# Attention prologue in another order: keys of two chunks first, and the first maxima woven between the memory reads

### Which function is being tuned?

```python
x = layernorm(x + attention(x)); x = layernorm(x + ffn(x))      # x: (2, 1024, 256) f32, eps 1e-5

def attention(x):                       # 4 queries x 8 heads of width 8, keys and values 64 wide
    q, k, v = x @ Wq.T, x @ Wk.T, x @ Wv.T
    probs = softmax(einsum('bsqhd,bthd->bqhst', q, k) / sqrt(8))
    a_dot = einsum('bqhst,bthd->bsqhd', probs, v)
    sigma_q = elu(q.reshape(b, s, 4, 64))
    a_mem = (sigma_q @ memory) / (sigma_q @ memory_norm)
    w = sigmoid(memory_weight)
    return a_dot * (1 - w) + a_mem * w

def ffn(x):                             # 256 -> 1024 -> 256, weights made ternary
    wu, wg, wd = (clip(round(W / mean|W|), -1, 1) * mean|W| for W in (W_up, W_gate, W_down))
    return (silu(x @ wu.T) * (x @ wg.T)) @ wd.T
```

### Which lines change?

On SyncE's queue the keys of chunks 0 and 1 are stored first and loaded into `kop`; the stores of the queries and the loads of `qop` follow, with the second query block of chunk 0 behind two loads of `qop`. `pck` gets two halves. TensorE turns both chunks, projects both chunks' keys, then the queries of chunk 0, both V, then the queries of chunk 1. The load of `W_up` moves from the start of ScalarE's queue to behind the copies of V. VectorE computes both batches' scales early; `bound_x` and `spread_bounds` are the two former parts of `scale_keys`. The first six maxima stand ahead of and between the scalings of chunk 0's memory reads, which formerly stood before all maxima; the later maxima move up, and two of them and the turn of step 0's maxima now stand ahead of chunk 2's memory reads. PSUM banks of the two first chunks are other ones.

```diff
+V = 3
+PROJ = ((0, 2), (1, 2), (0, 0), (0, 1), (0, V), (1, V), (1, 0), (1, 1),
+        (2, 2), (2, 0), (2, 1), (2, V), (3, 2), (3, 0), (3, 1), (3, V))
+SPLIT = tuple(cj for cj in PROJ if cj[1] != V)
...
-        pck = sb("pck", [DKV, KPIECES, HALF], FP16)
+        pck = sb("pck", [DKV, 2, KPIECES, HALF], FP16)
...
+            def store_keys(ch):
+
+                sp.wait_ge(rest_done, split_nth(ch, 2))
+                sp.dma_start(kd[ch // 2, ch % 2].rearrange("r f s -> f r s"), pck[:, ch % 2, :, :]).then_inc(pk_out[ch % 2], 16)
+
+            def store_queries(ch, j):
+
+                sp.wait_ge(lo_done, 2 * ch + mid_nth(j))
+                for n in range(2):
+                    dst = qd[ch // 2, ch % 2 * NQ + 2 * j + n].rearrange("a f s -> f a s")
+                    sp.dma_start(dst, pcs[j][DKV * n:DKV * (n + 1), :, :]).then_inc(pc_out[j], 16)
+
+            store_keys(0)
+            store_keys(1)
+            load_kop(0, 0)
+            load_kop(0, 1)
+            store_queries(0, 0)
+            sp.wait_ge(pc_out[0], 32)
+            load_qop(0, 0)
+            load_qop(0, 1)
+            store_queries(0, 1)
+            store_queries(1, 0)
+            store_queries(1, 1)
+            for ch in (2, 3):
                 if ch == 3:
                     move_max(0, 0)
-                for j in JOBS:
-                    if j < 2:
-                        sp.wait_ge(lo_done, 2 * ch + mid_nth(j))
-                        for n in range(2):
-                            dst = qd[b, hs * NQ + 2 * j + n].rearrange("a f s -> f a s")
-                            sp.dma_start(dst, pcs[j][DKV * n:DKV * (n + 1), :, :]).then_inc(pc_out[j], 16)
-                        if j == 0:
-                            load_kop(b, hs)
-                    else:
-                        sp.wait_ge(rest_done, 3 * ch + nth(j))
-                        sp.dma_start(kd[b, hs].rearrange("r f s -> f r s"), pck[:, :, :]).then_inc(pc_out[j], 16)
-                if ch == 0:
-                    sp.wait_ge(pc_out[0], 32)
-                    load_qop(0, 0)
-                if ch == 1:
-                    load_qop(0, 1)
+                store_keys(ch)
+                store_queries(ch, 0)
+                load_kop(1, ch - 2)
+                store_queries(ch, 1)
...
-                if ch == 3:
-                    split_max(0, 0)
                 for j in range(2):
                     pool.wait_ge(mid_done, 2 * ch + mid_nth(j))
                     pool.tensor_tensor(pcs[j][:, 2, :], rest[j][:, :], pcs[j][:, 1, :], ALU.subtract).then_inc(lo_done, 1)
                 if ch == 1:
                     add_mem(0)
                     add_mem(1)
+                if ch == 2:
+                    split_max(0, 0)
                 if ch > 1:
                     add_mem(ch)
 
...
-            act.dma_start(fraw_to(0), f_dram[0]).then_inc(f_in, 16)
...
+            def high(ch, j):
+
+                act.wait_ge(proj_ready, proj_nth(ch, j))
+                if ch in (0, 2):
+                    act.wait_ge(scale_step, 5 * (ch // 2) + 5)
+                if j == 2:
+                    if ch >= 2:
+                        act.wait_ge(pk_out[ch % 2], 16)
+                    nc.scalar.activation(pck[:, ch % 2, 0, :], ps[0:DKV, proj_bank(ch, j), :], ACT.Copy,
+                                         scale=kscale[0:DKV, ch // 2, 1:2].bitcast(F32)).then_inc(hi_done, 1)
+                else:
+                    if ch:
+                        act.wait_ge(pc_out[j], 32 * ch)
+                    nc.scalar.activation(pcs[j][:, 0, :], ps[:, proj_bank(ch, j), :], ACT.Copy,
+                                         scale=kscale[:, ch // 2, 0:1].bitcast(F32)).then_inc(hi_done, 1)
+
+            def middle(ch, j):
+
+                act.wait_ge(rest_done, split_nth(ch, j))
+                nc.scalar.activation(pcs[j][:, 1, :], rest[j][:, :], ACT.Copy).then_inc(mid_done, 1)
+
...
+            copy_x(0)
+            copy_x(1)
+            high(0, 2)
+            high(1, 2)
+            high(0, 0)
+            high(0, 1)
+            middle(0, 0)
+            middle(0, 1)
+            act.wait_ge(mw_in, 16)
+            nc.scalar.activation(w1[:, 1:2], w1[:, 0:1], ACT.Exp, scale=-1.0).then_inc(w_step, 1)
+            copy_v(0)
+            copy_v(1)
+            act.dma_start(fraw_to(0), f_dram[0]).then_inc(f_in, 16)
+            elu_exp(0)
+            for j in range(2):
+                high(1, j)
+                middle(1, j)
+            elu_exp(1)
+            sum_weight(0)
+            for ch in (2, 3):
+                copy_x(ch)
+                high(ch, 2)
+                high(ch, 0)
+                high(ch, 1)
+                middle(ch, 0)
+                middle(ch, 1)
+                copy_v(ch)
+                elu_exp(ch)
+                sum_weight(ch - 1)
...
+            bound_x(0)
+            spread_bounds(0)
+            bound_x(1)
             scale_keys(0)
-            for j in JOBS:
-                take_rest(0, j)
+            spread_bounds(1)
+            take_rest(0, 2)
+            take_rest(1, 2)
+            take_rest(0, 0)
+            take_rest(0, 1)
+            scale_keys(1)
             memory_weight_sigmoid()
             elu(0)
-            for j in JOBS:
-                take_rest(1, j)
+            for k in (0, 1):
+                take_rest(1, k)
+                early_max(k)
             for st in range(TPC):
+                early_max(2 + st)
                 scale_mem(0, st)
             elu(1)
-            early_max(0)
             for st in range(TPC):
-                early_max(1 + st)
+                early_max(6 + st)
                 scale_mem(1, st)
-            for k in (5, 6):
+            for k in (10, 11):
                 early_max(k)
-            scale_keys(1)
-            early_max(7)
             for p, j in enumerate(JOBS):
-                early_max(8 + p)
+                early_max(12 + p)
                 take_rest(2, j)
-            early_max(11)
-            early_max(12)
+            early_max(15)
             elu(2)
-            for st in range(TPC):
-                early_max(13 + st)
-                scale_mem(2, st)
+            early_max(16)
             early_max(17)
             copy_mt(0, 0, 2)
-            early_max(18)
+            for st in range(TPC):
+                early_max(18 + st)
+                scale_mem(2, st)
             for p, j in enumerate(JOBS):
                 take_rest(3, j)
-                early_max(19 + p)
-            early_max(22)
+                if p < 2:
+                    early_max(22 + p)
             elu(3)
-            early_max(23)
             for st in range(TPC):
...
-            for kc in range(KC):
-                turn_x(0, kc)
-            project(0, JOBS[0])
-            for kc in range(KC):
-                turn_x(1, kc)
+            for ch in range(2):
+                for kc in range(KC):
+                    turn_x(ch, kc)
+            project(0, 2)
             turn_bound(0)
-            for j in JOBS[1:]:
-                project(0, j)
+            project(1, 2)
+            project(0, 0)
+            project(0, 1)
+            turn_bound(1)
             project_v(0)
-            for j in JOBS:
-                project(1, j)
             project_v(1)
+            project(1, 0)
+            project(1, 1)
+            pe.wait_ge(rest_done, split_nth(1, 2))
+            pe.wait_ge(v_done, 2)
+            early_scores(0)
+            early_scores(1)
             for st in range(TPC):
+                early_scores(2 + st)
                 read_memory(0, st)
-            pe.wait_ge(mem_scaled, TPC)
-            pe.wait_ge(sig_done, 2)
-            early_scores(0)
             for st in range(TPC):
-                early_scores(1 + st)
+                early_scores(6 + st)
                 read_memory(1, st)
             for kc in range(KC):
-                early_scores(5 + kc)
+                early_scores(10 + kc)
                 turn_x(2, kc)
-            turn_bound(1)
             for p, j in enumerate(JOBS):
-                early_scores(7 + p)
+                early_scores(12 + p)
                 project(2, j)
-            early_scores(10)
+            early_scores(15)
             project_v(2)
-            early_scores(11)
-            early_scores(12)
-            for st in range(TPC):
-                early_scores(13 + st)
-                read_memory(2, st)
+            early_scores(16)
             early_scores(17)
-            for kc in range(KC):
-                turn_x(3, kc)
-            early_scores(18)
             pe.wait_ge(const_ready, CONSTS)
             pe.wait_ge(max_done, 18)
             turn_max(0, 0, 2)
-            project(3, JOBS[0])
-            pe.wait_ge(mt_copied, 1)
-            early_scores(19)
-            for p in (1, 2):
-                project(3, JOBS[p])
-                early_scores(19 + p)
+            for st in range(TPC):
+                if st == 1:
+                    pe.wait_ge(mt_copied, 1)
```

(101 more changed lines are left out.)

### What does the profiler show before the change?

The page is one execution under the profiler, slowest core; times in us unless marked ns, Lnnn a source line. Parts: engine busy times, 40 slices in busy tenths (PEclk is TensorE's granted clock), DMA queues, the critical chain, the costliest instruction groups (busy, mean ns, idle before and its releaser), DMA issues. The chain is left out here.

```text
span 822.4 us, 18177 instructions
## 1 busy us (share of the span) xinstructions
PE 757.6 (92%) x7116; PEld 254.7 (31%) x7116; DVE 718.3 (87%) x873; ACT 646.5 (79%) x1189; POOL 150.5 (18%) x222
## 2 busy tenths in 40 slices
PE   5646979999999999999999999999999999989996
PEld 3422432222222222222222222222222223345554
DVE  2457779999999999999999999999999997765556
ACT  2503259999999999999999999999999998864442
POOL 5311215361000000000000000000000350143444
PEclk9857659999999999999999999999999999999999
DMA  5331340201000000000000000000000000000001
GB/s 174 105 113 29 114 117 32 74 22 74 23 22 23 27 26 26 25 23 22 22 23 22 22 25 26 28 26 25 22 22 24 22 2 3 2 1 0 27 26 51
DMA packets 16893, 30.68 MB, mean 37 GB/s; under 512 B 4456, under 2 KB 12520, under 8 KB 16104
## 3 DMA queue, kind: packets, MB, share of 16 engines
q1 hardware_dynamic: 15688, 23.24, 8.7%
q10 hardware_dynamic: 1120, 6.29, 2.4%
HBM read 22.97 MB, written 5.77 MB: 35 GB/s over the span
## 5 line engine op out<-in xcount | busy, mean ns | idle before, releaser
L668 DVE TENSOR_REDUCE mx<-ps 128x1 f32<-128x1024 f32 x512 | 586.5, 1213 | 16.6 <-PE ps L980 15.9
L545 ACT ACTIVATE prob<-ps 128x512 f32<-128x512 f32 x1024 | 554.7, 597 | 44.4 <-PE ps L1014 31.7
L1028 PE MATMUL ps<-prob,vop 128*32 128x256 f32 x4096 | 327.9, 392 | 10.3 <-ACT acc_sb L534 10.3
L980 PE MATMUL ps<-kop,qop 48*128 48x512 f16 x1024 | 305.3, 392 | 13.5 <-DMA kop<-k_pieces 12.2
L1014 PE MATMUL ps<-qop,kop 51*128 51x512 bf16 x1024 | 312.0, 386 | 1.4 <-DVE wscale L852 0.8
L1028 PEld LDWEIGHTS ps<-prob,vop 128*32 128x32 f32 x4096 | 81.3, 108 | 214.9 <-issue 108.7
L1014 PEld LDWEIGHTS ps<-qop,kop 51*128 51x128 f16 x1024 | 61.6, 94 | 214.1 <-ACT prob L545 184.3
L393 POOL TENSOR_TENSOR mpc<-mx,zeros 128x16 bf16<-128x16 f32 x32 | 7.0, 220 | 498.5 <-DVE mx L668 498.5
L1137 PE MATMUL ps<-qop,upT 128*128 128x512 f16 x256 | 57.4, 379 | 6.5 <-DVE rest L784 6.3
L980 PEld LDWEIGHTS ps<-kop,qop 48*128 48x128 bf16 x1024 | 53.4, 95 | 25.4 <-issue 20.1
L445 POOL TENSOR_TENSOR prob<-rest,prob 128x512 f16<-128x512 f32 x32 | 37.0, 1167 | 44.5 <-ACT prob L564 44.5
(11 more groups left out here) (101 smaller groups left out, 388.2 us busy)
## 6 DMA issues: line engine op xcount, KB each, us to landing
qop<-q_pieces SPq DMA_DIRECT2D x64, 192.0 KB
q_pieces<-pcs SPq DMA_DIRECT2D x16, 192.0 KB, 3.3
fraw<-in_L_ffn_W_up ACTq DMA_DIRECT2D x2, 1024.0 KB, 8.0
xr<-in_L_attn_x SPq DMA_DIRECT2D x4, 512.0 KB, 7.6
fraw<-in_L_ffn_W_gate ACTq DMA_DIRECT2D x2, 1024.0 KB, 5.1
fraw<-in_L_ffn_W_down ACTq DMA_DIRECT2D x2, 1024.0 KB, 7.3
kop<-k_pieces SPq DMA_DIRECT2D x8, 192.0 KB
out<-kop SPq DMA_DIRECT2D x3, 512.0 KB, 2.9
```

The costliest lines, as they stand in the source:

```text
L545: nc.scalar.activation(prob[:, t % PSLOTS, :], ps[:, 4 + slot_of(t) % 3, :], ACT.Exp, scale=SCALE).then_inc(prob_done, 1)
L668: v.tensor_reduce(mx[:, c % 2, p:p + 1], ps[:, 2 * (p % 2):2 * (p % 2) + 2, :], AX.XY, ALU.max, negate=True).then_inc(max_done, 1)
L980: last = pe.matmul(ps[:, 2 * (p % 2) + half, :], qop[rows, c, j, P * st:P * (st + 1)], kop[rows, b, HG * hg + j, :], start=True, stop=True)
L1028: last = pe.matmul(ps[VW * j:VW * (j + 1), ACC, cols], vop[:, b, key_tile(t), HG * hg + j, :], prob[:, t % PSLOTS, cols], start=(group == ...
```

### What were the times without the change?

| | us |
|---|---|
| median of 3 runs (lowest, highest) | 823.22 (823.15, 824.37) |
| profiled execution, its own time | 824.2 |
| its span | 822.4 |
| TensorE / VectorE / ScalarE busy in the span | 757.6 / 718.3 / 646.5 |
| first scores start (TensorE, L980), after 12.19 us idle for `kop` | 51.16 |
| second chunk's ELU ends, first maximum (VectorE) | 42.7, 51.80 |
| first matmul of the main loop (TensorE, L1014) | 111.91 |

### What did the forecast say?

VectorE, its second maximum tied to the second query store, was taken to bound the prologue: dense from about 52, about 66 us to the loop at 118, 6 us later, taken as 5.3: 828.5 us, 8 in 10 between 820.0 and 836.0.

### Faster or slower?

The edit cost 1.7% of the run time.

| | before | after |
|---|---|---|
| median, us (4 runs each) | 823.8 | 836.59 (835.96 to 837.59) |
| ratio, 95% interval | | 1.017 [1.015, 1.0189] |
| span of the profiled execution, us | 822.4 | 834.2 |
| first scores | 51.16 | 46.22 |
| VectorE dense from | 51.80 | 55.31 |

What follows compares the result with a forecast made beforehand.

Steps and rivals of the forecast that it cites:

- the term for the loads: On SyncE's queue: query loads of 7 to 8 us each, second query store landed at 48 to 54, VectorE dense from about 52.
- The key term: On SyncE's queue: both chunks' key loads from 23 on, ahead of the first query store, which lands at 35 to 39.
- The stage sum: VectorE's work from its dense start near 52 to the main loop: about 66 us, loop at 118 instead of 111.9.
- The discount: Main loop start 6 us later, taken as 5.3 us of time because some may hide behind TensorE's projections.
- The strongest opposite case: Loads side by side on different DMA engines: second query store at 42, loop at 108, 819.5 us; faster had chance 0.22.

### Why the direction was right and the size was not

- **Main cause, as measured.** The change makes the kernel 12.8 us slower (823.8 to 836.59, ratio 1.017 [1.015, 1.0189]) in two about equal parts. First, the store of chunk 0's second query block was queued behind two broadcasting query loads, so its buffer came free at 54.59 instead of 34.80 us. VectorE has the remainder of the block that goes into this buffer (its step in the split of the queries) ahead of its second score maximum, and stood still for 7.22 us. With that one store issued ahead of the two loads the ratio fell from 1.017 to 1.0088, and the main loop began at 117.61 instead of 123.43. Second, four scalings of memory reads, an ELU and a remainder moved from the idle time before the first scores to behind them. With these put back as well, the ratio was 1.0014 [1.0001, 1.0026] and the loop began at 112.09, against 111.91 before the change.
- **Why nothing was gained even then.** With both put right the first scores came 4.1 us earlier than before the change, and 4.7 us of scale computation no longer stood behind them. From the first maximum to the main loop VectorE was idle for 21.2 us, against 13.3 before the change (20.8 in the changed kernel). The largest wait, 7.20 us against 2.88, is ahead of the remainder of chunk 3's keys: the early maxima that used to fill such waits had been moved up. The forecast has no term for this. It is read from the traces; no run changed the order of those maxima alone.
- **The forecast named the two parts, and slower.** It said that two key loads ahead of the first query store and two query loads ahead of the second would outweigh the earlier keys, since VectorE's order ties the second maximum to that second store. It also listed the scalings and the ELU that would now lie behind the first scores, though not the remainder. That is what the trace shows: the first scores came earlier (46.22 against 51.16, forecast near 45), and the loop later.
- **The step that failed: the term for the loads was too small.** The forecast priced a load of 384 KB at 7 to 8 us, from one store that had waited 8 us behind one load, and put the second store's landing at 48 to 54, VectorE dense from 52. Measured: from the issue of the query loads at 35.88 the first scores took 10.3 us and the second store's release 18.7 us (54.59). Two loads at 7 to 8 us are 14 to 16. The maxima behind the store began at 55.98, 4 us later than taken. By their shares the loads run on two or three of the 16 DMA engines (67 GB/s at a share of 0.17, 50 GB/s at 0.13); that the store's part on those engines queues behind them fits, but no view shows it engine by engine. With the same loads cut into one copy per DMA, the store was released at 42.72 and the kernel took 824.48 us.
- **The key term came out right by two misses.** The first store was taken to land at 35 to 39 and released at 35.9. But the key loads started at 18.66, not 23; 1.9 us of that came from W_up, which had left the front of its queue (20.52 with it put back), and the rest from the new order of the work. They then took 17.2 us to let the query loads go, where the forecast allowed 12 to 16; W_up, now beside them, makes some 3.3 of it (13.9 us with W_up first).
- **The stage sum came near for another reason.** From the dense part to the loop 66 us were forecast; from 55.98 to 123.43 it is 67.5. The items named do not give 66: on the 60.1 us of before, four scalings of about 0.55 us, an ELU (2.6 us from start to end, taken as 2.7) and two maxima of 1.2 us add 7.2, and the scale computation takes off 4.7, which makes about 63. What made the stretch longer was idle time of VectorE, 20.8 us against 13.3 (counted from 55.31), while its busy time grew by only 0.5, as the scale computation and one maximum had left it. Up to chunk 2's key projection it took 6.7 us more, with the scalings, the ELU, the remainder and four more maxima in it and without the scale computation; from chunk 2's ELU to chunk 3's key projection it took 3.0 more, with the two maxima and the turn ahead of chunk 2's reads.
- **The discount had no ground.** The 6 us were cut to 5.3 because some might hide behind TensorE's projections. Nothing hid: the loop start moved by 11.5 us, the span by 11.8. The time lies 8.1 us above the forecast of 828.5 and 0.6 us above the upper end of the range. Of the 8.1, the load term makes 4.0, the stage sum 1.5 and the discount 0.8; the other 1.9 are differences of medians (the kernel before at 823.8 instead of the 823.22 that the forecast started from, and a time that grew 1.3 us more than the loop start).
- **The strongest opposite case failed on its condition, and would have fallen short.** It had the loads run side by side on different engines, the second store landed at 42, the loop started at 108 and the time at 819.5 us. As broadcasts they run on two or three. With one copy per DMA the condition was met: first scores at 39.87, the store released at 42.72. But the loop began at 111.29 and the time was 824.48 us, level with the kernel before and not below, since the moved work still stood behind the first scores and VectorE waited 20.5 us on the way to the loop.

### What carries over to other kernels?

A store that frees a buffer which the critical engine needs soon belongs ahead of bulk loads in its queue, and its landing has to be priced with everything ahead of it on the engines it shares: here one place in the queue was worth 0.8% of the kernel. Before work is moved behind the event that the kernel waits for, look whether it stood in an idle gap: 5 us of it were free in front of the first scores and cost 5.5 us behind them. An earlier start is no gain by itself: filler work that is moved up is missing in the later waits, and with everything else put right the 4 us of earlier scores were lost in 7.9 us more idle time. An in-order engine that interleaves two chains takes the later of the two at each step, so the weave should put the chain that is surely ready first.

### What did the runs show of the hardware?

- A broadcasting load ran, by its share, on about as many DMA engines as it has copies. Three copies: 67 GB/s at a share of 0.17 (2.7 of 16). Two copies: 50 GB/s at 0.13 (2.1 of 16). The same query load as one DMA per copy: 156 GB/s at a share of 0.53, first scores 4.3 us after the issue instead of 10.3.
- A store of 384 KB behind two such loads of 384 KB each landed late: issued at 21.78, released at 35.95; issued from 38.54, released at 54.59. Ahead of the two query loads the second one's buffer was free by 39.09.
- More engines do not always help. Key loads of 64 KB in eight rows each, cut up, took 13.0 us from their issue to the landing of the store behind them, against 13.9 as broadcasts; in their stretch (25 to 35 us) the DMA share was 0.53 at 98 GB/s. No run here shows why.
- A load of 1 MB beside the key loads lengthened the time from their issue to the landing of the store behind them by 3.3 us (17.2 against 13.9). At the front of its queue it delayed the first chunk of x by about 2 us: in the changed kernel the bound on x began at 10.07 with it there and at 8.29 without.
